# An attention stage whose row maxima run half a batch ahead of the scores

**Trace summary.** The page is one execution under the profiler, slowest core; times in us unless marked ns, Lnnn a source line. Parts: engine busy times, 40 slices in busy tenths (PEclk is TensorE's granted clock), DMA queues, the critical chain, the costliest instruction groups (busy, mean ns, idle before and its releaser), DMA issues. The chain is left out here.

```text
span 1285.3 us, 19787 instructions
## 1 busy us (share of the span) xinstructions
PE 872.3 (68%) x5056; PEld 494.7 (38%) x5057; DVE 821.1 (64%) x2290; ACT 571.5 (44%) x1045; POOL 403.9 (31%) x457
## 2 busy tenths in 40 slices
PE   1322699911438788979797977775199936759967
PEld 0211588800213233333333333323188833436634
DVE  1556466642576778887878777723566637747654
ACT  0001355461004655655555555673255514525546
POOL 1775466601101010222222221122556631111123
PEclk9999999955757899999999898996599977979979
DMA  6252233221634343444434343000232323211133
GB/s 92 69 161 62 67 90 85 69 86 40 104 70 81 71 85 67 99 78 98 79 73 79 71 82 58 29 27 26 53 92 86 87 74 114 83 50 56 36 91 115
DMA packets 115669, 97.39 MB, mean 76 GB/s; under 512 B 19184, under 2 KB 103152, under 8 KB 113520
## 3 DMA queue, kind: packets, MB, share of 16 engines
q1 hardware_dynamic: 106896, 78.45, 27.1%
q0 software_dynamic: 8704, 18.11, 4.7%
HBM read 54.76 MB, written 41.48 MB: 75 GB/s over the span
## 5 line engine op out<-in xcount | busy, mean ns | idle before, releaser
L1140 DVE TENSOR_REDUCE heads_row_max<-heads_ring_ps 128x2 f32<-128x1024 f32 x256 | 307.0, 1219 | 112.1 <-PE heads_ring_ps L952 85.1
L1076 ACT ACTIVATE heads_prob<-heads_ring_ps 128x1024 f32<-128x1024 f32 x256 | 260.8, 1024 | 218.8 <-PE heads_ring_ps L933 216.8
L952 PE MATMUL heads_ring_ps<-heads_kx,heads_qx 64*128 64x512 f32 x512 | 130.7, 511 | 73.6 <-DMA heads_qx<-heads_kx 61.1
L933 PE MATMUL heads_ring_ps<-heads_qx,heads_kx 64*128 64x512 f32 x512 | 117.3, 462 | 60.8 <-DVE heads_row_max L1140 46.6
L921 PE MATMUL heads_value_ps<-heads_prob,heads_vx 128*32 128x512 f32 x1024 | 145.3, 641 | 9.7 <-ACT heads_prob L1076 9.5
L952 PEld LDWEIGHTS heads_ring_ps<-heads_kx,heads_qx 64*128 64x128 f32 x512 | 50.9, 197 | 206.9 <-issue 150.4
L1304 POOL DMA_INDIRECT moe_b_sorted_x<-route_xn,route_at_now x64 | 66.8, 1043 | 84.2 <-DVE route_at_now L1425 54.7
L933 PEld LDWEIGHTS heads_ring_ps<-heads_qx,heads_kx 64*128 64x128 f32 x512 | 49.6, 193 | 111.2 <-DVE heads_row_max L1140 81.1
L1667 POOL DMA_INDIRECT moe_a_sorted_y<-moe_a_expert_y,moe_a_expert_place x72 | 68.9, 958 | 51.6 <-issue 32.0
L1667 POOL DMA_INDIRECT moe_b_sorted_y<-moe_b_expert_y,moe_b_expert_place x72 | 69.0, 959 | 43.0 <-issue 31.7
L1304 POOL DMA_INDIRECT moe_a_sorted_x<-route_xn,route_at_now x64 | 65.8, 1028 | 33.4 <-issue 24.6
(11 more groups left out here) (309 smaller groups left out, 1892.9 us busy)
## 6 DMA issues: line engine op xcount, KB each, us to landing
heads_qx<-heads_spilled SPq DMA_DIRECT2D x64, 128.0 KB, 4.2
heads_kx<-heads_spilled SPq DMA_DIRECT2D x64, 128.0 KB, 6.1
heads_spilled<-heads_hi SPq DMA_DIRECT2D x24, 256.0 KB
moe_a_expert_x<-moe_a_sorted_x SPq DMA_DIRECT2D x72, 66.0 KB, 1.8
moe_b_expert_x<-moe_b_sorted_x SPq DMA_DIRECT2D x72, 66.0 KB, 1.8
heads_result<-moe_a_sorted_y SPq DMA_DIRECT2D x8, 512.0 KB, 6.9
heads_spilled<-heads_lo SPq DMA_DIRECT2D x16, 256.0 KB
ffn_a_result<-moe_b_sorted_y SPq DMA_DIRECT2D x8, 512.0 KB, 4.3
```

The lines of the kernel that those rows point to most:

```text
L933: last = nc.tensor.matmul(ring_ps[score_turn(at, n) % 3][:, low, :], rows(kx[at.par], head)[:, c * P:(c + 1) * P], rows(qx[at.par], head), ...
L952: last = nc.tensor.matmul(ring_ps[max_turn(at, n) % 3][:, low, :], rows(qx[at.par], head)[:, tile * P:(tile + 1) * P], rows(kx[at.par], he ...
L1076: nc.scalar.activation(prob[n % 4][:], ring_ps[score_turn(now, n) % 3][:], ACT.Exp, scale=float(DH) ** -0.5).then_inc(exp_done, 1)
L1140: nc.vector.tensor_reduce(row_max[:, half, :, slot % HALF, tile], ring_ps[max_turn(nxt, n) % 3][:], AX_X, ALU.max).then_inc(row_max_done, 1)
```

**Starting point.**

- time, median of 3 runs: 1289.1 us (1289.09 to 1292.91)
- the profiled execution, time and span: 1287.09 us, 1285.3 us
- granted TensorE clock, mean: 0.888 of full speed
- busy: TensorE, VectorE, ScalarE, GpSimd: 68%, 64%, 44%, 31% of the span
- row maxima, VectorE (128 x 1024 reduce): 256 of 1219 ns, 307.0 us
- exponentials, ScalarE (128 x 1024): 256 of 1024 ns, 260.8 us

**Computes.**

```python
def attn(x, w_qkv, w_out, b_out):              # x: 8 batches x 512 x 128, 16 heads of 8
    q, k, v = split_heads(x @ w_qkv)
    q, k = apply_rope(q, cos, sin), apply_rope(k, cos, sin)
    scores = einsum('bhqd,bhkd->bhqk', q, k) / sqrt(8)
    out = einsum('bhqk,bhkd->bhqd', softmax(scores), v)
    return merge_heads(out) @ w_out + b_out

def moe(x, router_w, w_gate, w_up, w_down):    # 8 experts, the best 2 for each token
    top, idx = top_k(x @ router_w.T, 2); g = sigmoid(top); g = g / (g.sum() + 1e-10)
    return sum over e of g_e * ((silu(x @ w_gate[e]) * (x @ w_up[e])) @ w_down[e])

x = x + 0.5 * moe(layernorm(x), ...)
x = x + attn(layernorm(x), ...)                # the stage that is changed
x = x + 0.5 * moe(layernorm(x), ...)
x = x + 0.5 * low_rank_ffn(layernorm(x), ...)
x = x + causal_attn(layernorm(x), ...)
x = x + 0.5 * low_rank_ffn(layernorm(x), ...)
```

**Modification.** The maxima of a batch run 16 pairs ahead of its scores instead of 32: in iteration t the first 16 pair steps take the second half of batch t's maxima and the last 16 the first half of batch t+1's. Maxima are turned, negated and placed by quarters instead of halves; the negation and the copy of the values go from VectorE to ScalarE. The projections of batch t+2 move from steps 7 to 23 to steps 45 to 59, and with them the spill and the expansion, which SyncE now issues for batch t+1 in iteration t instead of for t+2. The other side work stands at other steps, and the routing, combining and statistics on VectorE are cut into short pieces at several steps. Their operations stay the same.

```diff
-    M_B, V, XT, Q, QR, K, KR = 1, 3, 7, 11, 15, 19, 23
-    NORM = (27, 29, 32, 35)
-    M_A, BACK, PROJECT = 38, 41, 45
-    TAKE, COMBINE, STATISTICS, NORMALISE = 1, 41, 45, 53
-    ROUTE_STATISTICS, ROUTE_NORMALISE, ROUTE_XT, LOGITS, COUNT, EXPONENT = 50, 57, 59, 62, 25, 5
+    LAG = PAIRS // 2
+    QUARTER = PAIRS // 4
+    COUNT, NORM, BACK, PROJECT, V, ROUTE_XT, LOGITS = 1, (7, 10, 13, 16), 21, 24, 28, 38, 41
+    XT, Q, QR, K, KR = 45, 48, 51, 56, 59
+    TURN = (54, 4, 19, 35)
+    POSITIONS, GATES, CHOICE = (2, 4, 6), (9, 12, 15), (42, 44, 46, 47, 50, 53, 54)
+    ROUTE_STATISTICS, ROUTE_NORMALISE, EXPONENT = (27, 29), 33, 5
+    TAKE, COMBINE, STATISTICS, NORMALISE = 1, (18, 20, 22, 23), (30, 32), 36
...
-        row_max = sb("row_max", [P, 2, 2, HALF, NT])
-        neg_max = [sb(f"neg_max{k}", [32, P], F32R) for k in range(2)]
+        row_max = sb("row_max", [P, 4, 2, 2, NT])
+        neg_max = [sb(f"neg_max{q}", [16, P], F32R) for q in range(4)]
...
+        def maximum_in(t, n):
+
+            now, nxt = t.after(0), t.after(1)
+            if nxt and nxt.u == 0:
+                return (nxt, n) if n < LAG else None
+            if n < LAG:
+                return (now, n + LAG) if now else None
+            return (nxt, n - LAG) if nxt else None
+
+        ALONE, LAST = LAG, B * PAIRS - LAG
+
         def max_turn(at, n):
 
-            return n if at.u == 0 else PAIRS + 2 * PAIRS * (at.u - 1) + 2 * n
+            i = at.u * PAIRS + n
+            return i if i < ALONE else ALONE + 2 * (i - ALONE) + 1
 
         def score_turn(at, n):
-            return PAIRS + 2 * PAIRS * at.u + (n if at.u == B - 1 else 2 * n + 1)
+            i = at.u * PAIRS + n
+            return ALONE + (2 * i + 0 if i < LAST else LAST + i)
 
         def wait_for_ring(pe, turn):
 
             before = turn - len(ring_ps)
             if before < 0:
                 return
-            if before < PAIRS:
+            if before < ALONE:
                 pe.wait_ge(row_max_done, before + 1)
-                return
-            u, place = divmod(before - PAIRS, 2 * PAIRS)
-            if u == B - 1:
-                pe.wait_ge(exp_done, u * PAIRS + place + 1)
-            elif place % 2:
-                pe.wait_ge(exp_done, u * PAIRS + place // 2 + 1)
+            elif before < ALONE + 2 * LAST:
+                i, second = divmod(before - ALONE, 2)
+                if second == 0:
+                    pe.wait_ge(exp_done, i + 1)
+                else:
+                    pe.wait_ge(row_max_done, ALONE + i + 1)
             else:
-                pe.wait_ge(row_max_done, (u + 1) * PAIRS + place // 2 + 1)
+                pe.wait_ge(exp_done, before - ALONE - LAST + 1)
...
+                def place_max(at, q):
+                    sp.wait_ge(m_negated, at.u * 4 + q + 1)
+
+                    sp.dma_start(max_spilled[at.par, q].rearrange("a s i q -> (a s i) q"),
+                                 neg_max[q][:].bitcast(F32)).then_inc(max_spill_done[q], 16)
+                    sp.wait_ge(max_spill_done[q], 16 * (at.u + 1))
                     for par in range(2):
                         row = 64 * par + MAX_ROW
-                        sp.dma_start(qx[at.par][row:row + 1, half * HALF:(half + 1) * HALF, :].bitcast(F32),
-                                     max_spilled[at.par, half, par].rearrange("s i q -> s (i q)").unsqueeze(0)
-                                     ).then_inc(m_placed[at.par][half], 16)
+                        sp.dma_start(qx[at.par][row:row + 1, 2 * q:2 * q + 2, :].bitcast(F32),
+                                     max_spilled[at.par, q, par].rearrange("s i q -> s (i q)").unsqueeze(0)
+                                     ).then_inc(m_placed[at.par][q], 16)
 
                 def spill(at):
 
@@ -848,28 +873,31 @@
                     if at := t.after(4):
                         norm.load(sp, at)
                         norm.fetch(sp, at)
+                    if at := t.after(1):
+                        spill(at)
+                    if at := t.after(0):
+                        place_max(at, 1)
+                    if at := t.after(1):
+                        sp.wait_ge(spill_done[at.par], SPILLS * (at.pair + 1))
+
+                        if prev := t.after(-1):
+                            sp.wait_ge(score_done, (prev.u + 1) * PAIRS)
+                        expand(at, 0)
+                    if at := t.after(0):
+                        place_max(at, 2)
+                    if at := t.after(1):
+                        expand(at, 1)
+                    if at := t.after(-1):
+                        sp.wait_ge(y_done[at.par], at.pair + 1)
+                        sp.dma_start(dst_v[at.u], y[at.par][:]).then_inc(y_stored[at.par], 16)
                     if at := t.after(0):
 
                         sp.wait_ge(y_done[at.par], at.pair)
                         sp.wait_ge(kept[at.par], 16 * (at.pair + 1))
                         sp.dma_start(res[at.par][:], src_v[at.u]).then_inc(res_loaded[at.par], 16)
-                        place_max(at, 1)
-                    if at := t.after(2):
-                        spill(at)
-                        sp.wait_ge(spill_done[at.par], SPILLS * (at.pair + 1))
-
-                        if now := t.after(0):
-                            sp.wait_ge(score_done, now.u * PAIRS + PAIRS // 2)
-                        expand(at, 0)
+                        place_max(at, 3)
                     if at := t.after(1):
                         place_max(at, 0)
-                    if at := t.after(-1):
-                        sp.wait_ge(y_done[at.par], at.pair + 1)
-                        sp.dma_start(dst_v[at.u], y[at.par][:]).then_inc(y_stored[at.par], 16)
-                    if at := t.after(2):
-                        if now := t.after(0):
-                            sp.wait_ge(score_done, (now.u + 1) * PAIRS)
-                        expand(at, 1)
                     if at := t.after(3):
...
+                def turn_max(at, q):
+                    pe.wait_ge(row_max_done, at.u * PAIRS + (q + 1) * QUARTER)
+                    nc.tensor.transpose(misc_ps[0:16, 0:P], row_max[:, q].rearrange("p a s i -> p (a s i)"),
...
                         if now and k % 2:
                             score(now, k // 2)
-                        if now and k == M_B:
-
-                            pe.wait_ge(m_negated, now.u * 2 + 1)
-                            if now.after(-2):
-                                pe.wait_ge(router.logit_copied, now.u - 1)
+                        if (of := maximum_in(t, k // 2)) and k % 2:
+                            score_for_max(*of)
+                        if past and k == COUNT:
+
+                            if nxt:
+                                pe.wait_ge(sin_done, (nxt.u + 1) * 2)
+                            elif now:
+                                pe.wait_ge(m_negated, now.u * 4 + 1)
+                            router.count(pe, past)
+                        if now and k == TURN[1]:
+
+                            if past:
+                                pe.wait_ge(router.count_done, past.u + 1)
+                            else:
+                                pe.wait_ge(sin_done, (nxt.u + 1) * 2)
+                            pe.wait_ge(m_negated, now.u * 4 + 1)
                             turn_max(now, 1)
...
+                        if ahead and k == XT:
+                            if prev:
+                                pe.wait_ge(router.logit_copied, prev.u + 1)
+                            elif now:
+                                pe.wait_ge(m_negated, now.u * 4 + 4)
+                            elif nxt:
+                                pe.wait_ge(v_copied, nxt.u + 1)
+                            norm.transpose(pe, ahead)
+                        if ahead and k == Q:
+                            pe.wait_ge(xt_copied, ahead.u + 1)
+                            product(ahead, w["qk"][:, 0, :], qk_done)
+                        if ahead and k == QR:
+                            pe.wait_ge(cos_done, ahead.u * 2 + 1)
+                            product(ahead, w["rot"][:, 0, :], qk_done)
+                        if nxt and k == TURN[0]:
+
+                            if ahead:
+                                pe.wait_ge(sin_done, ahead.u * 2 + 1)
+                            else:
+                                pe.wait_ge(router.logit_copied, prev.u + 1)
+                            turn_max(nxt, 0)
+                        if ahead and k == K:
+                            pe.wait_ge(sin_done, ahead.u * 2 + 1)
+                            if nxt:
+                                pe.wait_ge(m_negated, nxt.u * 4 + 1)
+                            product(ahead, w["qk"][:, 1, :], qk_done)
...
+                        for q in range(4):
+                            at = now if q else nxt
+                            if at and k == TURN[q] + 1:
+                                act.wait_ge(m_turned, at.u * 4 + q + 1)
+
```

(238 more changed lines are left out.)

75 lines of the change are left out of this document (20 added, 55 removed).

**Outcome.** Slower: a run takes 5.6% more time than it did.

The kernel after takes 1362.5 us (median of 4 runs, 1358.45 to 1367.81) against 1289.8 us before: ratio 1.0561, 95% interval 1.0515 to 1.0608. It is 73 us slower, and the time lies above the predicted range (1258 to 1338 us).

The account below looks back on a forecast made before the run. It took SyncE's DMA queue, with the second quarter's maxima held behind the writes of Q and K, to set about 69 us a batch: 38 + 7 x 69 + 51 = 572 us against 543.5, predicting 1317 us, range 1258 to 1338.

Parts of the forecast that it names:

- The front: Attention stage before the first exponential: 57 us less 16 reduces of 1.22 us, 38 us.
- The tail behind the seven batches: End of the attention stage: half a batch with both kinds of work and 16 scores alone, about 51 us.
- the sum: Whole attention stage: 38 + 7 x 69 + 51 = 572 us against 543.5, so 28 us slower.
- The hold in the loop: Second quarter's max write on SyncE, behind writes of Q and K: 8 us to first write, 26 writing, 2 placing.
- the last term of the loop: Rest of each batch after the second quarter's maxima are placed: 39 steps of 0.89 us, in a batch of about 69.
- The way to the other side: Small write not held, batches near 57 us: 38 + 7 x 58 + 51 = 495 us, 1241 us total; faster 0.32.
- the rival: Attention stage without the small write held behind big ones: 495 us, giving 1241 us; faster overall 0.32.

**Why the prediction was right in direction and wrong in size.**

**The main cause.** The change moves the projections of Q and K to the end of a batch and the DRAM writes of their results to the start of the next. These writes are slow: five of 256 KB are seen landed 31.8 us after the first issue, in stretches at a share of 0.13 to 0.14 of the DMA engines and 51 to 52 GB/s. The next quarter's maxima are placed by transfers issued behind them, and the next expansion starts only when they have landed. TensorE then stands about 14 us in each of seven batches (96.5 us in all). With nothing but those writes halved (each issued as two of 64 rows), the changed kernel took 1236.0 us instead of 1362.5, and the wait was gone: the seven batches took 59.8 us each instead of 73.6. In shares of the old time the slow writes cost 0.093 (1.0561 less 0.9627, about 120 us) in the new kernel and 0.032 (42 us, measured by the same edit in the old kernel) in the old one. The difference, 78 us, covers the whole of the 73 us lost.

**The front.** I forecast 38 us from the first maximum to the first exponential, by taking 16 reduces of 1.22 us from the old 57; it measured 37.2. The number was right by luck. With the writes halved the old order, with all its 32 reduces, has a front of 44.1 us, while the new order has 37.2 us with either kind of writes. So about 13 of the 20 us came from the slow writes leaving the front and 7 from the new order. The tail behind the seven batches, forecast as 51 us, took 55. Left out of the sum were the stage's first maximum, 4 us later (338.5 against 334.4), and the kernel behind the stage, 3 us longer.

**The hold in the loop.** I forecast that the max write would be held behind the writes of Q and K: 8 us to the first of them, 26 us of writing, 2 us of placing, 36 in all. Over the seven batches the placing of the first quarter and the reads of the second lie 33.9 us apart (34.7 in the batch shown, 513.17 to 547.87). The mechanism was right. The two parts were off in opposite directions: 3.4 us to the first write against 8, and 30.6 from there to the reads against 28. With the max transfers put on ScalarE's own queue, the small write landed within 4.6 us although the big ones were seen landed only 20 us later, so it was the shared queue that held it.

**The step that failed** is the last term of the loop, "39 steps of 0.89 us", 35 us; it measured 39.6 on the average of seven batches. To it comes a slip: the terms as written (8, 26, 2 and 34.7) add up to 70.7 us a batch, and the sum went on with 69. The batches were 73.6 us apart (366.62 to 881.70 over seven). Of the 4.6 us a batch that were missing, 4.9 are the last term and 1.7 the slip, less the 2.1 by which the hold was shorter. Seven times 4.6 is 32 of the 35 us by which the stage (607 against 572) missed.

In the batch shown the last term took 40.9 us (547.87 to 588.73). From the reads of the second quarter to the next turn of maxima, four steps on, it was 7.0 us (547.87 to 554.84): TensorE came out of an idle stretch at a granted clock of 0.50, and its first score pair took 0.79 us where 0.50 is usual. The 16 steps to the last quarter took 14.0 us, 0.88 each, as forecast. The 19 steps from there to the next batch's first quarter took 19.9 us, 1.05 each. The rate of 0.89 was a whole batch without stalls, 57 us, over its 64 steps, and rested on VectorE's busy time in a whole batch; but the last stretch isn't bound by VectorE. In the changed kernel with the halved writes, where TensorE has no wait for placed maxima, the same two stretches (552 to 566 and 566 to 587 us) are (busy time of TensorE, its weight loads, VectorE, ScalarE and GpSimd, granted clock, DMA share, GB/s):

```profile
552.00:566.00 14.00, 12.72 (x87) 5.63 (x85) 13.99 (x35) 9.64 (x14) 2.48 (x4) 1.00 0.73 117
566.00:587.00 21.00, 17.65 (x99) 6.57 (x99) 18.13 (x32) 12.07 (x18) 2.64 (x2) 0.92 0.04 12
```

In the first VectorE is busy throughout. In the second, with the routing's logits and the projections of the batch after next, no engine is. So the slow pace of this stretch doesn't come from the slow writes. That it comes from the order of steps, in which the work goes back and forth between engines that run in order, is my reading; no run tried another order.

**The way to the other side** (no held writes, 58 us a batch, 1241 us) describes the batches of the new order without the slow writes well: 59.8 us measured, and 1236.0 us in all. That the total is so near is in part luck: the stage took 503 us and not the 495 of that sum, but its first maximum came 17 us earlier than in the old kernel (317.6 against 334.4), which the sum hadn't counted. Nor is it shown that the new order gains. The old order with the same halved writes took 1243.9 us, 8 us more, and the two ratios, 0.9627 [0.9590, 0.9663] and 0.9678 [0.9636, 0.9719], overlap. In the two profiled executions the stage, from its first maximum to the end of its last exponential, was 19 us shorter in the new order (503.4 against 522.6), but that of the new order was the fastest of its four runs by 8 us. So whether the order gains, and how much, these runs don't settle. Most of the stalls that it was to shorten came from the slow writes: with these halved, the old order lost its waits for the expansion and for placed maxima too. The sum for the rival had counted the removal of those stalls as an effect of the order.

**Why the writes were slow.** The slow writes' DRAM side had an outermost dimension of 2, and a share of 0.13 is that of two of 16 engines. The Trainium skill, "DMA: Bandwidth & Descriptors", section "Why a DMA increments its semaphore by 16 and not by 1", says that a transfer issued in this way is spread over the largest number of engines, up to 16, that divides the slowest dimension of both sides. The trace agrees: a share of 0.13 before, also with several of the writes issued one behind the other, and 0.92 after the edit, which makes that dimension 64 on both sides; the same bytes landed in 13.4 us instead of 31.8. No run halved the writes and kept the 2, so that it is this dimension and not the smaller size rests on the Trainium skill's rule. The Trainium skill, "DMA: Bandwidth & Descriptors", section "Queues, rings and completion order", says that each engine consumes its descriptors of one queue in ring order and takes turns between queues. The runs agree: behind the writes in the same queue the small write landed with them, from another queue within 4.6 us.

**What to carry to other kernels.**

Before moving a transfer closer to its use, read how long it really takes to land and at what DMA share. Here stretches in which all compute engines idled at a share of 0.13 and 51 GB/s were no limit of bandwidth (the halved writes reached 207 GB/s): giving the DRAM side of each write an outermost dimension of 64 instead of 2 brought 42 us in the old order, where the reordering alone lost 73. By these runs, a small transfer that the critical engine waits for doesn't belong behind large ones in a queue, nor behind an issuing engine's wait for them. A pace for part of a batch is read from that part, not from the batch's mean. And a term that comes out right is no proof of its working: here the front did, for another reason.

**What the runs showed of the hardware that was not expected.**

- Two writes of 64 rows (128 KB) in place of one of 128 rows (256 KB) cut the landing of 1.31 MB from 31.8 to 13.4 us, though the issues doubled in number (about 0.6 us each). 6 to 7 us of the 13.4 passed before the second tensor was ready (530.0 to 536.5).
- With four big writes issued just ahead, SyncE itself stood: the fifth took 6.14 us to issue and the 8 KB max write behind it 6.12 us, against 0.31 us for the max write of the first quarter, with no big write just ahead of it.
- The DMA share went up sevenfold (0.13 to 0.92), but the rate only fourfold (51 to 207 GB/s). Why isn't shown.
